# Self-attention block in fp32: t and the value and residual products as plain fp32 matmuls, x transposed on TensorE

### Which function is being tuned?

```python
q, k, v, r = (jnp.einsum('bmd,de->bme', x, W) for W in (Wq, Wk, Wv, Wr))
scores = jnp.einsum('bme,bne->bmn', q, k)
alphas = jax.nn.softmax(scores, axis=2)
new_e = jnp.einsum('bmn,bne->bme', alphas, v)
return jax.nn.relu(r + new_e)
```

### What was edited?

t is one fp32 matmul per half and each 128-row product one fp32 matmul, in place of three fp32r passes each; the rounding on ScalarE and the subtraction on GpSimd go away. x is loaded in whole rows of 512 bytes, two transfers a step; TensorE transposes it in four 128 x 128 tiles per half against the identity into a PSUM bank of its own, `xt_ps`, and VectorE copies that bank to `xt` where it did its own transpose before. The transposes for step n + 2 stand ahead of each `project_t` in TensorE's order. VectorE now does one residual addition between its two copies.

```diff
-    x_blocks = x.flatten_outer_dims().rearrange("(c n i) (q j) -> c q i n j", n=C * T * Q, i=S, q=Q)
+    x_chunks = x.flatten_outer_dims().rearrange("(c t p) d -> c p t d", p=P, t=C * T)
...
+        xt_ps = ps("xt_ps", [P, N])
...
 
-            def load(n, r):
-
-                for q in range(Q):
-                    sp.dma_start(x_in[q * S:(q + 1) * S, r].rearrange("i c (n j) -> i (c n) j", j=S),
-                                 x_blocks[n, q]).then_inc(x_loaded[r], 16)
-
-            def load_quad(c, qs, loaded):
-
-                for q in qs:
-                    sp.dma_start(x_in[q * S:(q + 1) * S, 0, c].rearrange("i (n j) -> i n j", j=S),
-                                 x_blocks[0, q][:, c * T * Q:(c + 1) * T * Q]).then_inc(loaded, 16)
+            def load(n, r, c):
+                sp.dma_start(x_in[:, r, c].rearrange("p (t d) -> p t d", d=D), x_chunks[n][:, c * T:(c + 1) * T])\
+                  .then_inc(x_loaded[r], 16)
 
             def reload(n, r):
-                sp.wait_ge(xt_ready, (n - R) * C + C)
-                load(n, r)
+                sp.wait_ge(x_ready, (n - R) * C + C)
+                for c in range(C):
+                    load(n, r, c)
 
             def swap_v(n, r):
...
+            def transpose_x(n, k, r, c):
+                pe.wait_ge(x_loaded[r], k * 32 + 32 if past(n, 1) or c else 32)
+                if past(n, 1) or c:
+                    pe.wait_ge(xt_ready, n * C + c)
+                for t in range(T):
+                    last = pe.transpose(xt_ps[:, t * P:(t + 1) * P], x_in[:, r, c, t * P:(t + 1) * P], ident[:])
+                last.then_inc(x_ready, 1)
+
             def project_t(n, r, c):
-                pe.wait_ge(xt_lo_ready, n * C + c + 1)
-                if past(n, 1) or c:
+                pe.wait_ge(xt_ready, n * C + c + 1)
+                if past(n, 1):
                     pe.wait_ge(t_copied, n * C + c)
+                elif c == 0:
+                    pe.wait_ge(g_copied, 1)
                 else:
-                    pe.wait_ge(g_lo_ready, 1)
-                xh, xl = xt_hi[:, r, c], xt_lo[:, r, c]
-                pe.matmul(t_ps[:], g_hi[:], xh, start=True, stop=False)
-                pe.matmul(t_ps[:], g_lo[:], xh, start=False, stop=False)
-                pe.matmul(t_ps[:], g_hi[:], xl, start=False, stop=True).then_inc(t_ready, 1)
+                    pe.wait_ge(t_copied, 1)
+                pe.matmul(t_ps[:], g[:], xt[:, r, c], start=True, stop=True).then_inc(t_ready, 1)
 
             def product(n, r, c, quarters=None):
                 for h in range(2):
                     if past(n, 1) or c:
                         pe.wait_ge(prod_copied, (n * C + c) * 2 + h - 1)
                     elif h == 0:
-                        pe.wait_ge(w_lo_ready, 1)
+                        pe.wait_ge(rv_loaded, 32)
                     for e in range(2):
                         t = 2 * h + e
-                        xh, xl = xt_hi[:, r, c, t * P:(t + 1) * P], xt_lo[:, r, c, t * P:(t + 1) * P]
-                        pe.matmul(prod[:, h, e], xh, w_hi[:], start=True, stop=False)
-                        pe.matmul(prod[:, h, e], xh, w_lo[:], start=False, stop=False)
                         if quarters and t == T - 1:
 
                             quarters()
-                        last = pe.matmul(prod[:, h, e], xl, w_hi[:], start=False, stop=True)
+                        last = pe.matmul(prod[:, h, e], xt[:, r, c, t * P:(t + 1) * P],
+                                         w_in[:, 2:4, :].rearrange("p a b -> p (a b)"), start=True, stop=True)
...
 
+                if exists(n + 2):
+                    transpose_x(*at(n, k, r, 2), 0)
                 if scored:
                     project_t(n + 1, (r + 1) % R, 0)
                 if exists(n) and past(n, 1):
...
+                    transpose_x(*at(n, k, r, 2), 1)
                 if scored:
                     project_t(n + 1, (r + 1) % R, 1)
                 if exists(n):
...
+            transpose_x(0, 0, 0, 0)
+            transpose_x(0, 0, 0, 1)
             run(pe, step, -1, PAIRS + 1)
...
-            for q in range(2, Q):
-                act.dma_start(x_in[q * S:(q + 1) * S, 0, 0].rearrange("i (n j) -> i n j", j=S),
-                              x_blocks[0, q][:, 0:T * Q]).then_inc(x_first, 16)
+            act.dma_start(x_in[:, 0, 0].rearrange("p (t d) -> p t d", d=D), x_chunks[0][:, 0:T])\
+               .then_inc(x_loaded[0], 16)
...
@@ -324,12 +315,6 @@
             act.wait_ge(w_t_ready, 1)
             act.copy(w_t[:], pt_ps[:, 0]).then_inc(w_t_copied, 1)
 
-            def round_x(n, r, c):
-                act.wait_ge(xt_ready, n * C + c + 1)
-                if past(n, R):
...
                                y_pre[:, r % 2, c].rearrange("p e (h d) -> p e h d", h=2), ACT.Relu).then_inc(y_ready, 1)
 
-            round_x(0, 0, 0)
             act.wait_ge(g_ready, 1)
-            act.copy(g_hi[:], t_ps[:, 0:D]).then_inc(g_hi_ready, 1)
-            act.wait_ge(rv_loaded, 32)
...
-            def transpose_x(n, k, r, c):
-                if not past(n, 1) and c == 0:
-                    dve.wait_ge(x_first, 64)
-                elif c == 0 or not past(n, 1):
-                    dve.wait_ge(x_loaded[r], k * 64 + 64)
+            def copy_xt(n, r, c):
+                dve.wait_ge(x_ready, n * C + c + 1)
                 if past(n, R):
-                    dve.wait_ge(xt_lo_ready, (n - R) * C + c + 1)
+                    dve.wait_ge(prod_ready, ((n - R) * C + c) * 2 + 2)
                     dve.wait_ge(s_ready, (n - R) * 2 + 2)
...
                 if exists(n + 2):
-                    transpose_x(*at(n, k, r, 2), 0)
-                    transpose_x(*at(n, k, r, 2), 1)
+                    copy_xt(n + 2, (r + 2) % R, 0)
                 if exists(n - 2):
                     add_residual(n - 2, (r - 2) % R, 0)
+                if exists(n + 2):
+                    copy_xt(n + 2, (r + 2) % R, 1)
+                if exists(n - 2):
                     add_residual(n - 2, (r - 2) % R, 1)
                 if exists(n - 1):
                     copy_pt(n - 1, (r - 1) % R)
...
-            def rest_of_x(n, r, c):
-                pool.wait_ge(xt_hi_ready, n * C + c + 1)
-                pool.tensor_tensor(xt_lo[:, r, c], xt[:, r, c], xt_hi[:, r, c], ALU.subtract).then_inc(xt_lo_ready, 1)
-
```

More of the change, by code:

```diff
@@ L24, in recommender_self_attention @@
     fp32 = mybir.dt.float32
-    fp32r = mybir.dt.float32r
     ALU = mybir.AluOpType
@@ L35, in recommender_self_attention @@
     R = 4
-    S = 32
-    Q = P // S
     N = T * P
@@ L58, in recommender_self_attention @@
         w_t = sb("w_t", [P, 2, D])
[L59 to L62, removed]
+        g = sb("g", [P, D])
         ident = sb("ident", [P, P])
@@ L66, in recommender_self_attention @@
         xt = sb("xt", [P, R, C, N])
-        xt_hi = sb("xt_hi", [P, R, C, N], fp32r)
-        xt_lo = sb("xt_lo", [P, R, C, N], fp32r)
         t_sb = sb("t_sb", [P, 2, C, N])
@@ L95, in recommender_self_attention @@
         g_ready = sem("g_ready")
[L96 to L100, removed]
+        g_copied = sem("g_copied")
         x_loaded = [sem(f"x_loaded_{s}") for s in range(R)]
@@ L103, in recommender_self_attention @@
         y_stored = [sem(f"y_stored_{s}") for s in range(R)]
+        x_ready = sem("x_ready")
         xt_ready = sem("xt_ready")
-        xt_hi_ready = sem("xt_hi_ready")
-        xt_lo_ready = sem("xt_lo_ready")
         t_ready = sem("t_ready")
@@ L186, in step @@
                     store(n - 2, (r - 2) % R)
-            load_quad(0, range(2), x_first)
-            load_quad(1, range(Q), x_loaded[0])
+            load(0, 0, 1)
             for n in range(1, R):
-                load(n, n)
+                for c in range(C):
+                    load(n, n, c)
             run(sp, step, -2, PAIRS + 2)
@@ L325, in _ @@
             act.copy(w_t[:], pt_ps[:, 0]).then_inc(w_t_copied, 1)
-            def round_x(n, r, c):
-                act.wait_ge(xt_ready, n * C + c + 1)
-                if past(n, R):
-                    act.wait_ge(prod_ready, ((n - R) * C + c) * 2 + 2)
-                act.copy(xt_hi[:, r, c], xt[:, r, c]).then_inc(xt_hi_ready, 1)
             def copy_t(n, r, c):
@@ L357, in rectify @@
                                y_pre[:, r % 2, c].rearrange("p e (h d) -> p e h d", h=2), ACT.Relu).then_inc(y_ready, 1)
-            round_x(0, 0, 0)
             act.wait_ge(g_ready, 1)
-            act.copy(g_hi[:], t_ps[:, 0:D]).then_inc(g_hi_ready, 1)
-            act.wait_ge(rv_loaded, 32)
-            act.copy(w_hi[:], w_in[:, 2:4, :].rearrange("p a b -> p (a b)")).then_inc(w_hi_ready, 1)
-            round_x(0, 0, 1)
+            act.copy(g[:], t_ps[:, 0:D]).then_inc(g_copied, 1)
             def step(n, k, r):
@@ L370, in step @@
                     exponentials(n, r)
-                if exists(n + 2):
-                    round_x(n + 2, (r + 2) % R, 0)
                 for h in range(2):
@@ L379, in step @@
```

(21 more changed lines are left out.)

### Where does the old version spend its time?

The page is one execution under the profiler, slowest core; times in us unless marked ns, Lnnn a source line. Parts: engine busy times, 40 slices in busy tenths (PEclk is TensorE's granted clock), DMA queues, the critical chain, the costliest instruction groups (busy, mean ns, idle before and its releaser), DMA issues.

```text
span 923.9 us, 35614 instructions
## 1 busy us (share of the span) xinstructions
PE 906.3 (98%) x12568; PEld 816.6 (88%) x12568; DVE 672.6 (73%) x1155; ACT 724.5 (78%) x1413; POOL 474.8 (51%) x518
## 2 busy tenths in 40 slices
PE   8799999999999999999999999999999999999996
PEld 7799989998998998999899898899989989899995
DVE  4477777777767777777777777777777777777764
ACT  5578878887887887788788788778878878887885
POOL 4355554554555555455455545545555554554551
PEclk9899999999999999999999999999999999999998
DMA  9798988988998898888889889889889988988835
GB/s 146 142 194 186 197 182 194 186 181 190 191 186 182 194 185 181 193 187 183 188 192 185 183 194 186 181 192 189 184 185 193 185 182 193 187 181 191 185 105 149
DMA packets 703128, 168.42 MB, mean 182 GB/s; under 512 B 538752, under 2 KB 703104, under 8 KB 703104
## 3 DMA queue, kind: packets, MB, share of 16 engines
q1 hardware_dynamic: 701616, 167.76, 86.5%
q10 hardware_dynamic: 1488, 0.33, 0.2%
HBM read 67.37 MB, written 67.11 MB: 146 GB/s over the span
## 4 chain that ended last, share of the span: by engine, by line
PE 96%; SPq 3%; DMA 1%; ACT 0%; issue 0%; DVE 0%
PE s_ps L252 15%; PE att_ps L269 14%; PE prod L234 13%; PE prod L239 13%; PE prod L235 13%; PE t_ps L221 9%; PE t_ps L223 6%; PE t_ps L222 6%; PE pt_ps L280 6%; SPq L154 2%; DMA v_swapped<-ev 1%; SPq L160 0%; SPq L171 0%; ACT y_out L356 0%; DVE y_pre L434 0%
## 5 line engine op out<-in xcount | busy, mean ns | idle before, releaser
L475 POOL TENSOR_TENSOR xt_lo<-xt,xt_hi 128x512 fp32r<-128x512 f32 x255 | 327.7, 1285 | 364.8 <-ACT xt_hi L331 364.8
L239 PE MATMUL prod<-w_hi,xt_lo 128*128 128x256 f32 x1024 | 288.8, 282 | 4.7 <-DMA v_swapped<-ev 4.7
L337 ACT COPY t_sb<-t_ps 128x512 f32<-128x512 f32 x256 | 150.4, 587 | 178.9 <-PE t_ps L223 178.9
L234 PE MATMUL prod<-w_hi,xt_hi 128*128 128x256 f32 x1024 | 289.4, 283 | 0.0
L235 PE MATMUL prod<-w_lo,xt_hi 128*128 128x256 f32 x1024 | 288.5, 282 | 0.0
L343 ACT COPY ev<-prod 128x512 f32<-128x512 f32 x512 | 275.7, 594 | 6.0 <-PE prod L239 5.5
L405 DVE TENSOR_REDUCE row_max<-s_ps 128x8 f32<-128x512 f32 x128 | 88.5, 692 | 217.5 <-PE s_ps L252 217.5
L234 PEld LDWEIGHTS prod<-w_hi,xt_hi 128*128 128x128 f32 x1024 | 193.8, 189 | 23.0 <-ACT ev L343 0.4
L235 PEld LDWEIGHTS prod<-w_lo,xt_hi 128*128 128x128 f32 x1024 | 194.0, 189 | 6.3
L239 PEld LDWEIGHTS prod<-w_hi,xt_lo 128*128 128x128 f32 x1024 | 194.5, 190 | 4.9 <-issue 4.9
L482 POOL TENSOR_TENSOR p_norm<-probs,row_inv 128x256 f32<-128x256 f32 x256 | 151.5, 612 | 73.2 <-DVE row_inv L422 73.2
(11 more groups left out here) (33 smaller groups left out, 871.7 us busy)
## 6 DMA issues: line engine op xcount, KB each, us to landing
out_dram<-y_out SPq DMA_DIRECT2D x128, 512.0 KB, 3.4
x_in<-in_r_x_dram SPq DMA_DIRECT2D x508, 128.0 KB, 3.0
v_swapped<-ev SPq DMA_DIRECT2D x256, 128.0 KB, 2.4
x_in<-in_r_x_dram SPq DMA_DIRECT2D x6, 64.0 KB, 2.9
x_in<-in_r_x_dram ACTq DMA_DIRECT2D x2, 64.0 KB, 2.3
w_in<-in_L_rec_Wk_dram ACTq DMA_DIRECT2D x1, 64.0 KB, 2.1
w_in<-in_L_rec_Wq_dram SPq DMA_DIRECT2D x1, 64.0 KB, 2.3
w_in<-in_L_rec_Wr_dram ACTq DMA_DIRECT2D x1, 64.0 KB, 2.8
```

What stands on the lines that cost most here:

```text
L234: pe.matmul(prod[:, h, e], xh, w_hi[:], start=True, stop=False)
L239: last = pe.matmul(prod[:, h, e], xl, w_hi[:], start=False, stop=True)
L475: pool.tensor_tensor(xt_lo[:, r, c], xt[:, r, c], xt_hi[:, r, c], ALU.subtract).then_inc(xt_lo_ready, 1)
```

### How fast was the old version?

| | |
|---|---|
| time, median of 3 | 922.19 us (921.62 to 923.29) |
| profiled execution: its time, its span | 925.75 us, 923.9 us |
| TensorE matmul busy | 906.3 us (98%) |
| ScalarE busy | 724.5 us (78%) |
| VectorE busy | 672.6 us (73%) |
| GpSimd busy | 474.8 us (51%) |
| chain that ended last | 96% TensorE |
| DMA packets | 703128, mean 182 GB/s |

### What was expected?

TensorE, busy for all 400.00 us of the middle stretch, was taken to set the end; products +0.66, t +0.36 and transposes +0.87 made about +1.88 us a step, +241 us over 128 steps: 1163 us, range 1130 to 1205.

### What happened to the run time?

The edit cost 29.3% of the run time.

The changed kernel takes 1191.94 us (median of 4, 1190.88 to 1193.57) against 921.98 us before: ratio 1.2926, interval 1.2904 to 1.2949, so 270 us slower.

A forecast was written before the change was run, and what follows sets the result against it.

The forecast's parts named there:

- TensorE sets the end and relief elsewhere is worth nothing: Middle stretch: TensorE is busy all 400.00 us, so work taken from ScalarE and GpSimd and longer load packets lie off the path.
- An fp32 column costs 1.72 ns: TensorE's wide fp32 matmuls: each column was priced at 1.7 to 2.0 ns, likely 1.72.
- Products +0.66 us and t +0.36 us a step: TensorE, per step: 2048 product columns take 3.52 us instead of 2.86, 1024 t columns 1.76 instead of 1.40.
- Transposes +0.87 us: TensorE, per step: 8 new transposes of x at 0.11 us each add 0.87 us.
- The strongest way to the other side, a wide fp32 matmul at twice an fp32r pass, 854 us: TensorE: at 0.93 ns a column products and t fall 1.4 us, transposes add 0.87; about 854 us; chance of faster 0.03.
- No wait is added, since TensorE has over 2 us of other work between two uses of the transpose bank: VectorE's copies out of the one transpose bank: they return it in time, so no wait was added.

### Why was the prediction right, and which term it lacked?

The kernel is slower because TensorE, already busy for all of the steady stretch (400.00 of 400.00 us before), was given 1.74 us more work in a step of 7.01 us. This is the main cause, and it was measured in parts. With fp32 matmuls alone the kernel took 1037.40 us, 114 us more than before. With the long-row loads and TensorE's transposes alone, and p_t copied early, it took 1022.86 us, 99 us more. With both and p_t copied early it took 1142.37 us, 219 us more. The remaining 49.6 us up to 1191.94 us are a wait for VectorE, told in the last point below.

- *TensorE sets the end and relief elsewhere is worth nothing:* right. The kernel with fp32 alone had ScalarE and GpSimd freed of the splitting and still took what its TensorE pieces sum to, 7.92 us a step. The granted clock is 1.00 in the steady stretch before and after.
- *An fp32 column costs 1.72 ns:* right. It had been priced as two records at the rate of a transpose, because score's 16 matmuls left 32 records. Eight records of 256 columns took 1.73 us, 1.69 ns a column in both records together, 432 ns a product. Three fp32r passes took 3 x 119 = 357 ns before. So a single fp32 matmul costs 3.6 passes and replaces three. The Trainium skill, "FP8 and Floating Point Precision", section "TensorE Precision Notes", says that true fp32 takes four passes through the array. The trace agrees roughly, at 432/119 = 3.6; the measured ratio is what the sum goes by.
- *Products +0.66 us and t +0.36 us a step:* the products measured +0.60 (3.46 against 2.86), and t only +0.12 (1.72 against 1.60). The prediction had set 1.40 us for t before and left out the 0.20 us by which the first t pass after the attention was longer (0.43 against 0.23 us). That surcharge passed to the transposes, which now come first after the attention: 0.59 against 0.44 us.
- *Transposes +0.87 us:* right for the transposes themselves, two groups of four of 0.44 us each. With the 0.15 us after the attention they measured +1.03. For 128 x 128 fp32 in a row that is 0.11 us each. The Trainium skill, "TensorE: Matmul & The Clock Gate", section "Part 4: PE-mode transpose", gives about 275 ns for a bf16 transpose in a kernel's context. That is near the recorded busy time of one here (280 ns), not the time that each adds to the chain, which is 109 ns.
- *The strongest way to the other side, a wide fp32 matmul at twice an fp32r pass, 854 us:* did not happen; it costs 3.6 passes.
- *No wait is added, since TensorE has over 2 us of other work between two uses of the transpose bank:* this is the step that failed. The bank did come back in time: in the whole run TensorE waited for it 2.5 us, all in the first 40 us. But VectorE does its operations in the order of the program, and its copy of the second transposed x and a residual addition stood ahead of the copy of the transposed softmax p_t. p_t's transposes had ended 0.44 us before that x was ready, yet its copy had to wait for x and for both operations: it began 5.47 us after the step's first transposes, against 3.75 us with the order changed. The copy ended at 414.56 us of the trace, and TensorE was through with the pieces ahead of the step's last product at 414.62, which left no time to load that product's weights ahead (their load began at 414.74, after 0.52 us of idle). The product waited until 414.77, and its two records took 0.67 us instead of 0.43. That is 0.39 us in three steps of four and 0.55 us in the fourth, where the loop over the steps turns (steps of 9.14 and 9.30 us against 8.75), 49.6 us in all by the measured times. Moving the copy of p_t and one residual addition ahead of the copy of x, and nothing else, took the kernel from 1191.94 to 1142.37 us.

TensorE's own work came out at +1.74 us a step where +1.88 was predicted, and the wait for p_t, predicted as zero, put about 0.4 us on top. The two errors have opposite signs, so 1191.94 us lies above the predicted 1163 but within its range of 1130 to 1205. That the range held is partly luck: had TensorE's work come out as forecast, the wait would have made it 1163 + 50 = 1213 us.

### What carries over to other kernels?

Where one engine is busy throughout the steady step, price a change by what each new piece adds to the chain of waits, not by its recorded busy time, and count records where one matmul makes two. When work moves to the engine that sets the end, its hand-over operations also move in another engine's order: walk through that order and ask of each operation what it now waits for, and what stands behind it. A copy whose input is ready early should not queue behind one whose input is made late.

### What did the runs show of the hardware that was not expected?

A wait of 0.15 us ahead of a matmul cost 0.38 us: with the weight load held back too, the fp32 product after it took 0.67 us for two records instead of 0.43, and the fp32r pass 0.35 instead of 0.12, the same 0.23 to 0.24 us in both. In the first steps of the changed kernel no gap is seen (step from 51.17 to 60.14 us), yet the load of the last product's weights began only after 0.35 us of idle, and the eight records of that half took 1.95 us instead of 1.73. The piece that comes first after the attention's 64 x 64 matmuls was 0.15 to 0.20 us longer in each kind seen: the first t pass took 0.43 instead of 0.23 us before, the fp32 t 1.06 instead of 0.86 with fp32 alone, the first group of transposes 0.59 instead of 0.44 after.
